# Routing logits taken with the attention output, ranking one step earlier, unrolled steps, split pad writes and early first slots in a mixture-of-experts block

**Profile.** One profiled execution on the slowest core, in us unless ns is written; L12 is line 12 of the kernel. 1 busy time (PEld: TensorE's weight loads), 2 busy tenths in 40 slices (PEclk: granted clock), 3 DMA queues, 4 the chain that ended last, 5 costly groups with the idle time before them and its releaser, 6 DMA issues.

```text
span 358.2 us, 7758 instructions
## 1 busy us (share of the span) xinstructions
PE 272.7 (76%) x1723; PEld 219.2 (61%) x1724; DVE 238.3 (67%) x811; ACT 182.7 (51%) x464; POOL 171.8 (48%) x221
## 2 busy tenths in 40 slices
PE   1988886838296858444499999998999999999500
PEld 0445553515173534311499989998999899989400
DVE  4357886475667637450288878887888788878824
ACT  3446572516173342300167767776777677767300
POOL 4000064707074664771026656665666567656710
PEclk9999998969588965558599999999999999999955
DMA  3998001101010100121222222222222222117059
GB/s 110 343 273 269 21 30 32 52 7 52 7 44 24 55 30 31 53 74 46 54 67 76 62 60 55 66 62 62 58 60 59 59 58 58 54 59 235 31 171 312
DMA packets 31819, 29.83 MB, mean 83 GB/s; under 512 B 4993, under 2 KB 29505, under 8 KB 31665
## 3 DMA queue, kind: packets, MB, share of 16 engines
q1 hardware_dynamic: 24704, 18.38, 18.1%
q0 software_dynamic: 4320, 8.92, 7.6%
q10 hardware_dynamic: 2768, 2.23, 1.9%
HBM read 17.51 MB, written 12.01 MB: 82 GB/s over the span
## 4 chain that ended last, share of the span: by engine, by line
PE 38%; issue 13%; DVE 11%; POOL 7%; DMA 5%; another core or an unknown queue 4%; SPq 3%; ACT 2%; DVEq 1%; POOLq 0%; ACTq 0%
PE bank L674 7%; PE bank L656 6%; PE bank L657 6%; PE bank L658 6%; PE bank L664 5%; POOL result_rows L1213 4%; PE bank L676 3%; DMA w_all<-result_rows 3%; PE bank L644 2%; POOL w_all L1208 2%; SPq L444 1%; PE bank L590 1%; SPq L443 1%; PE bank L550 1%
## 5 line engine op out<-in xcount | busy, mean ns | idle before, releaser
L1189 POOL DMA_INDIRECT sorted_rows<-row_buf,position x64 | 64.8, 1012 | 93.3 <-issue 51.4
L1213 POOL DMA_INDIRECT result_rows<-w_all,xs x71 | 70.9, 999 | 21.1 <-issue 19.9
L590 PE MATMUL bank<-all_ones 128*128 128x512 bf16 x205 | 67.1, 441 | 13.5 <-DMA bkv<-L_conv_bv_dram 7.6
L674 PE MATMUL bank<-w_down,act_hi 128*128 x213 | 59.0, 345 | 1.5 <-ACT y_parts L845 0.8
L1208 POOL TENSOR_TENSOR w_all<-y_parts 128x128 f32<-128x128 f32 x71 | 32.5, 457 | 54.7 <-ACT y_parts L845 53.6
L656 PE MATMUL bank<-w_up,xs_hi 128*128 x142 | 54.9, 386 | 0.0
L1112 DVE TENSOR_TENSOR w_all<-bank,b_all 128x384 f32<-128x384 f32 x71 | 39.5, 557 | 23.0 <-PE bank L658 22.7
L840 ACT ACTIVATE act_hi<-bank 128x384 fp32r<-128x384 f32 x71 | 34.9, 491 | 29.4 <-issue 15.8
L657 PE MATMUL bank<-w_up,xs_lo 128*128 x142 | 48.7, 343 | 0.0
L658 PE MATMUL bank<-w_up,xs_hi 128*128 x142 | 48.5, 342 | 0.0
L676 PE MATMUL bank<-w_down,act_lo 128*128 x213 | 47.6, 224 | 0.0
(11 more groups left out here) (137 smaller groups left out, 431.6 us busy)
## 6 DMA issues: line engine op xcount, KB each, us to landing
xs<-sorted_rows SPq DMA_DIRECT2D x71, 65.0 KB, 1.8
w_all<-result_rows SPq DMA_DIRECT2D x16, 256.0 KB, 4.1
w_all<-L_ffn_W_dram SPq DMA_DIRECT2D x2, 1536.0 KB, 8.7
x_all<-x_dram SPq DMA_DIRECT2D x8, 256.0 KB, 4.3
out_dram<-w_all ACTq DMA_DIRECT2D x8, 256.0 KB, 4.0
w_all<-L_ffn_W_dram SPq DMA_DIRECT2D x3, 512.0 KB, 11.3
b_all<-L_ffn_b_dram SPq DMA_DIRECT2D x1, 1536.0 KB, 9.3
result_rows<-w_all,xs POOLq DMA_INDIRECT x71, 2.3
```

What stands on the lines that cost most here:

```text
L590: nc.tensor.matmul(bank[free_bank][:].rearrange("p (a b) -> p a b", a=4), all_ones[:], all_ones[:].unsqueeze(1).broadcast_to([P, 4, P]), s ...
L674: nc.tensor.matmul(bank[7][:, 0:2 * C], act_hi[s.par][:, k * P:(k + 1) * P], w, start=(k == 0), stop=False)
L1189: nc.gpsimd.indirect_dma_start(out=sorted_rows.ap(), out_offset=bass.IndirectOffsetOnAxis(ap=position[u.par][:, c:c + 1], axis=0), in_=row ...
L1213: nc.gpsimd.indirect_dma_start(out=result_rows.ap(), out_offset=bass.IndirectOffsetOnAxis(ap=xs[s.ring][:].bitcast(I32)[:, DEST:DEST + 1], ...
```

**Starting point.**

- time, median of 3 runs: 361.66 us (361.49 to 361.95)
- time of the profiled execution, and its span: 359.97 us, 358.2 us
- PE busy: 272.7 us (76%)
- DVE busy: 238.3 us (67%)
- ACT busy: 182.7 us (51%)
- POOL busy: 171.8 us (48%)
- granted TensorE clock, mean: 0.883
- first stage, to the last unit's rank: 0 to about 151 us
- from there to the first slot's matmuls: about 151 to 173.7 us
- slots: about 173.7 to 340 us
- results, sum and store: about 340 to 358 us

**Computes.**

```python
# x: 16 images x 16 x 16 pixels x 128 channels = 4096 tokens; 8 experts, top 2, hidden size 384
n = layernorm(x, eps=1e-6)
q, k, v = n @ Wq + bq, n @ Wk + bk, n @ Wv + bv           # 64 columns each
maps, vectors = softmax(k, over tokens of an image), softmax(v, over tokens of an image)
x = x + einsum(vectors, einsum(q, maps)) @ Wr + br        # attention with a residual
t = layernorm(x, eps=1e-5)
logits = t @ Wg                                           # 128 -> 8 experts
top_logits, top_idx = top_k(logits, 2); w = softmax(top_logits)
h, g = t @ W1[e], t @ W3[e] + b3[e]
out = x + sum over the two experts of w * ((silu(h) * g) @ W2[e])
```

**Patch.**

- The gate weights, with their mean over the channels taken out, are multiplied into the attention's output weights at the start, so that attention gives 8 more columns per token, the logits' part from attention; another small matmul on the normalised x gives the part from x. The gap between the two best logits is scaled by the reciprocal standard deviation afterwards. The transposes of the normalised tokens, their copy and the matmul on them are gone, as is VectorE's pass that adds `br` (TensorE now puts `br` into PSUM).
- The expert choice of a unit is made in the same step as its attention, its rank, weights and places in the next one, which is one step earlier than before.
- ScalarE scales the softmax instead of VectorE. The steps are unrolled; within them there are no `keep_busy` matmuls but for eight in each of two early steps.
- The weights of three experts are loaded first and are rounded and split by GpSimd; those of the other five are rounded and split by ScalarE and VectorE during the steps.
- Half of the eight padding blocks are issued from ScalarE's queue. The first eight slots are loaded without waiting for the last unit's scatters where the slots are full without them.
- In the slots, all of `down`'s products with `act_hi` come ahead of those with `act_lo`.

```diff
     SPARE = NS - K * TOK // P
-    LOOPED = NU - 4
+    LOADED_FIRST = 3
+    EARLY = 3
     ROW = P + 2
...
-        def run_units(eng, iteration, first=2):
-
-
-            for i in range(-2, first):
-                iteration(Step(0, i))
-            with eng.Fori(1, 1 + LOOPED // 2) as q:
-                iteration(Step(q, first - 2))
-                iteration(Step(q, first - 1))
-            for i in range(first + LOOPED, NU + 1):
+        def run_units(iteration):
+
+            for i in range(-3, NU + 2):
                 iteration(Step(0, i))
...
+        def pad_region(eng, e):
+            n_rows = eng.value_load(count_i[0:1, e:e + 1], min_val=0, max_val=TOK)
+            eng.dma_start(sorted_rows[ds(n_rows + e * REGION, P), :], pad_rows[:, e, :]).then_inc(pads_in, 16)
...
-            sp.dma_start(w_all[:, :, 0, :], W1.rearrange("e c f -> c e f")).then_inc(expert_in, 16)
-            sp.dma_start(w_all[:, :, 1, :], W3.rearrange("e c f -> c e f")).then_inc(expert_in, 16)
-            for k in range(KF):
-                sp.dma_start(w_all[:, :, 2, k * C:(k + 1) * C],
-                             W2[:, k * P:(k + 1) * P, :].rearrange("e p d -> p e d")).then_inc(expert_in, 16)
-            with sp.Fori(2, NU // 2) as q:
-                load_x(Step(q, 0))
-                load_x(Step(q, 1))
+
+            def load_experts_of(first, last, done):
+                sp.dma_start(w_all[:, first:last, 0, :], W1[first:last].rearrange("e c f -> c e f")).then_inc(done, 16)
+                sp.dma_start(w_all[:, first:last, 1, :], W3[first:last].rearrange("e c f -> c e f")).then_inc(done, 16)
+                for k in range(KF):
+                    sp.dma_start(w_all[:, first:last, 2, k * C:(k + 1) * C],
+                                 W2[first:last, k * P:(k + 1) * P, :].rearrange("e p d -> p e d")).then_inc(done, 16)
+
+            load_experts_of(0, LOADED_FIRST, early_in)
+            for u in range(4, NU):
+                load_x(Step(0, u))
+            load_experts_of(LOADED_FIRST, E, late_in)
...
-            for e in range(E):
-                n_rows = sp.value_load(count_i[0:1, e:e + 1], min_val=0, max_val=TOK)
-                sp.dma_start(sorted_rows[ds(n_rows + e * REGION, P), :], pad_rows[:, e, :]).then_inc(pads_in, 16)
+            for e in range(0, E, 2):
+                pad_region(sp, e)
             sp.wait_ge(table_ready, 1)
 
             def load_rows(q, b):
@@ -450,10 +488,14 @@
                 at_least(sp, y_out[b], q * 16)
                 first = sp.value_load(slot_row[0:1, ds(s, 1)], min_val=0, max_val=E * REGION + (SPARE - 1) * P)
                 if isinstance(s, int) and s == 0:
-
                     sp.wait_ge(pads_in, 16 * (E + SPARE))
-                    for i in range(2):
-                        sp.wait_ge(scattered[i], 16 * SCATTERS * (NU // 2))
+                    sp.wait_ge(scattered[0], 16 * SCATTERS * (NU // 2))
+                if isinstance(s, int) and s < FILLED_FIRST:
+
+                    rows = sp.value_load(rows_needed[0:1, s:s + 1], min_val=ROWS_FILLED, max_val=ROWS_ALL)
+                    wait_in_front(sp, waited_sp, (scattered[1], rows))
+                elif isinstance(s, int) and s == FILLED_FIRST:
+                    sp.wait_ge(scattered[1], ROWS_ALL)
                 sp.dma_start(xs[b][:], sorted_rows[ds(first, P), :]).then_inc(xs_in[b], 16)
...
+            def spread_br(u):
+                at_least(pe, x1_ready, u.n)
+                pe.wait_ge(br_ready, 1)
+                for m in range(2):
+                    nc.tensor.matmul(bank[4 + m][:, 0:2 * CE].rearrange("p (s c) -> p s c", s=2), ones_row[:],
+                                     br_parts[:].unsqueeze(1).broadcast_to([2, 2, CE]), start=True, stop=False)
+
             def attend(u):
                 pe.wait_ge(mix_sb, u.n + 1)
-                at_least(pe, x1_ready, u.n)
                 for t in range(TPU):
                     m, s = t // 2, t % 2
-                    o = bank[4][:, t * C:(t + 1) * C]
+                    o = bank[4 + m][:, s * CE:(s + 1) * CE]
                     last = nc.tensor.matmul(o, probs[u.par][VDIM:P, m, s * P:(s + 1) * P],
-                                            mix[VDIM:P, m * C:(m + 1) * C], start=True, stop=True)
+                                            mix[VDIM:P, m * CE:(m + 1) * CE], start=False, stop=(s == 1))
                 last.then_inc(attn_ps, 1)
 
-            def transpose_tn(u):
-                pe.wait_ge(tn_ready, u.n + 1)
-                at_least(pe, tnt_sb, u.n)
+            def logits_of_x(u):
+
+                at_least(pe, x_logits_sb, u.n)
                 for t in range(TPU):
-                    last = nc.tensor.transpose(bank[5][:, t * P:(t + 1) * P], row_buf[u.par][:, t, 0, 0:C], ident[:])
-                last.then_inc(tnt_ps, 1)
-
-            def route(u):
-                pe.wait_ge(tnt_sb, u.n + 1)
-                at_least(pe, rows_ready, u.n)
-                for t in range(TPU):
-                    last = nc.tensor.matmul(bank[6][:, t * E:(t + 1) * E], tn_t[:, t * P:(t + 1) * P], wg[:],
+                    last = nc.tensor.matmul(bank[6][:, t * E:(t + 1) * E], xn_t[:, t * P:(t + 1) * P], wg_mid[:],
                                             start=True, stop=True)
-                last.then_inc(logits_ps, 1)
+                last.then_inc(x_logits_ps, 1)
...
-            def keep_busy(free_bank, n):
+            def keep_busy(n, o=bank[7]):
 
 
                 for _ in range(n):
-                    nc.tensor.matmul(bank[free_bank][:].rearrange("p (a b) -> p a b", a=4), all_ones[:],
+                    nc.tensor.matmul(o[:].rearrange("p (a b) -> p a b", a=4), all_ones[:],
                                      all_ones[:].unsqueeze(1).broadcast_to([P, 4, P]), start=True, stop=True)
 
             def iteration(i):
 
-                new, old = i.shift(1), i.shift(-1)
-
-                keep_busy(7, 3)
-                if exists(new):
-                    transpose_xn(new)
-                keep_busy(7, 1)
+                later, new, old = i.shift(2), i.shift(1), i.shift(-1)
                 if exists(i):
                     transpose_probs(i)
-                keep_busy(7, 1)
-                if exists(i.shift(-2)):
-                    rank(i.shift(-2))
-
-                keep_busy(6, 1)
+                    spread_br(i)
+                if exists(old):
+                    if old.n == NU - 1:
+                        pe.wait_ge(rows_ready, NU - 1)
+                        count_rows(bank[7][:, E:2 * E], counts_ps)
+                if exists(i):
+                    weigh_tokens(i)
+                if exists(old):
+                    rank(old)
+                if exists(i):
+                    mix_channels(i)
                 if exists(new):
                     project_kv(new)
-                if isinstance(i.n, int) and i.n == -1:
-                    weights_product()
-                keep_busy(6, 2)
-                if exists(i):
-                    weigh_tokens(i)
-                    keep_busy(6, 2)
-                    mix_channels(i)
-                keep_busy(6, 3)
-                if exists(old):
-                    transpose_tn(old)
-                keep_busy(6, 1)
+                    logits_of_x(new)
                 if exists(i):
                     attend(i)
-                keep_busy(6, 3)
-                if exists(old):
-                    route(old)
+                if i.n == -2:
+                    transpose_wq()
+                    transpose_wr()
+                    mean_of_wg()
+                if exists(later):
+                    transpose_xn(later)
+                if i.n == -2:
+                    logits_of_weights()
+                if i.n == -1:
+                    weights_product()
+                if i.n in (-1, 0):
+                    keep_busy(8)
 
             pe.wait_ge(dve_consts, 2)
+            keep_busy(10)
             pe.wait_ge(pool_consts, POOL_CONSTS)
             pe.wait_ge(kv_in, 16 * 4)
-            run_units(pe, iteration)
-            rank(Step(0, NU - 1))
+            run_units(iteration)
 
             pe.wait_ge(rows_ready, NU)
-            nc.tensor.matmul(bank[7][:, 0:E], all_ones[:], seen[:], start=True, stop=True).then_inc(counts_ps, 1)
-
-
+            count_rows(bank[7][:, 0:E], counts_ps)
+
+            keep_busy(24, bank[0])
             pe.wait_ge(table_ready, 1)
-            pe.wait_ge(w_lo_ready, E)
-            keep_busy(7, 24)
+            pe.wait_ge(early_lo_ready, EARLY)
+            pe.wait_ge(w_lo_ready, E - EARLY)
...
             def down(s, e):
 
+                pe.wait_ge(act_hi_ready, s.n + 1)
+                at_least(pe, y_sb, s.n)
+                w = [w_down[:, ds(e, 1), k, :, :].rearrange("p a h c -> p (a h c)") for k in range(KF)]
+                for k in range(KF):
+                    nc.tensor.matmul(bank[7][:, 0:2 * C], act_hi[s.par][:, k * P:(k + 1) * P], w[k],
```

(286 more changed lines are left out.)

117 lines of the change are left out of this document (84 added, 33 removed).

**Estimate beforehand.** The prediction took a chain of small operations across TensorE, ScalarE and VectorE to bound the stage ahead of the slots, with no engine full there. Its terms, 24 + 5 + 9 - 4 = 34 us saved, gave 328 us, range 315 to 343.

**Outcome.** The kernel now needs 4.3% less time.

The changed kernel took 346.03 us (344.13 to 347.62, four runs), against 361.58 us for the kernel before: a ratio of 0.957 (95% interval 0.951 to 0.964). That is faster, but less than half of the forecast 34 us, and outside the range.

What follows compares the result with a forecast made beforehand.

Steps and rivals of the forecast that it cites:

- the first rows come earlier: At the front of the stage ahead of the slots, ranking one step earlier brings the first rows perhaps 5 us forward.
- the padding: Between last rank and first slot's load, two queues halve SyncE's issue of about 18 us, saving 9 us.
- the step of 11.5 us: Ahead of the slots, a shorter chain cuts each step from 14.9 to 11.5 us, saving 24 us over seven.
- The loop's waits: In the steps' chain, most of three unnamed waits, 14.5 us in all, belong to the loop and go with it.
- the clock and the slots' start: A loss of 4 us set against the gains, for a lower clock and a slower start of the slots.
- constants in front of real matmuls: In TensorE's steps, constant matmuls delay real ones; removing them helps shorten the chain, with no separate size given.
- Slots: The slots have a full TensorE and keep their pace.

Runs made afterwards that it cites:

- the reordered kernel: The changed kernel with the same operations, only their order within a step moved on TensorE, ScalarE and VectorE: 341.70 us, ratio 0.940 to the kernel before.
- the reordered kernel with constants: The changed kernel with its operations in the other order and twelve constant matmuls in each step: 352.48 us, ratio 0.969 to the kernel before.

**Why the forecast gain came out less than half.**

**The outcome.** The change made the kernel 15.6 us faster, 361.6 to 346.0, where 34 were forecast. The missing part is one term: shorter steps were to bring 24 us and brought 0.8. In the two profiled executions, 12.4 us apart, the gain lies behind the steps: the last unit's residual is followed by its last rank after 9.0 us instead of 16.3, because choice and rank come one step earlier, and the first slot starts 14.9 us after the last rank instead of 22.5. The first residual came 3.3 us later, and the seven steps between first and last residual took 105.5 us instead of 106.3. The slots' 184.4 us stayed the same. The remaining 3 us of the medians' difference are the spread of single executions, 344.1 to 347.6 us for the changed kernel and 360.0 to 362.0 for the one before.

**Right: the first rows come earlier.** The prediction gave 5 us to ranking one step earlier, at the front. GpSimd's first scatter moved from 46.4 to 42.0 us, 4.4 us; counted over the whole first stage, 7.3 us gained behind the last residual less the 3.3 lost at the start are 4.0. The start lost something first: while GpSimd split the three early experts' weights, VectorE's eight-column operations with two inputs from SBUF took 0.9 to 1.8 us instead of 0.17. The timeline of the changed kernel:

```profile
23.13 1.80 POOL L1331 TENSOR_TENSOR w_up<-w_all,w_up 128x768 fp32r<-128x768 f32 x1
```

```profile
23.22 1.73 DVE L1021 SCALAR_TENSOR_TENSOR rstd<-newton,rough 128x8 f32<-128x8 f32 x1
...
25.82 1.84 DVE L1024 SCALAR_TENSOR_TENSOR shift<-mean_var,rstd 128x8 f32<-128x8 f32 x1
```

The five operations from 21.06 to 27.66 us took 0.84 us at 12.52 to 13.36, ahead of the split. No kernel was run with the split moved away, so what it costs the whole is not measured. The Trainium skill, page "SBUF — State Buffer", section "SBUF: two separate sides", says that a VectorE operation with two SBUF inputs and a GpSimd operation that reads SBUF lock one another out of a shared pair of ports for a whole instruction; the stretched operations agree with it.

**Right, and a little too large: the padding.** The prediction halved some 18 us of padding by a second queue and counted 9 us. The whole way to the first slot became 7.6 us shorter, and with the padding put back on one queue the kernel lost 5.4 us by the ratios (in the profiled executions the way took 20.7 us instead of 14.9). The way is no fixed sum, though: in variants of the changed kernel with the same code there, but other steps ahead of it, it took 10.6, 17.9 and 20.9 us, as the pace of SyncE's queue differed (last section). What the early loads of the first slots are worth was not measured by itself. In the changed kernel the first load was issued at 159.45 us, behind the last scatter at 156.68; in the reordered kernel it went out at 152.45, ahead of the last scatter at 154.50.

**Wrong: the step of 11.5 us.** This one term was to bring 24 of the 34 us. It took some 2 us a step for the unnamed waits and put the rest, over 1 us, at the work taken out, without following what that work held up. The step stayed at 15.1 us, where it had been 15.2, and the runs show a gain and a loss of one size in this:

- *The loop's waits, a gain.* It was assumed that most of the 14.5 us of unnamed waits belong to the loop. The kernel before with only its steps written out took steps of 14.0 instead of 15.2 us and 1.9% less time. So the assumption held for about half: 8 us in the last rank's time, and the unnamed waits of the chain fell from 15.6 to 7.1 us; 6.2 us of them stand in the changed kernel. But they also fell to 6.9 us when only the constant matmuls were taken out and the loop stayed, so that they belong to the loop alone is not shown. The Trainium skill, page "Runtime: NRT & Kernel Launch", section "Instruction fetch mechanics", says that a taken branch breaks the sequential prefetch of instructions and stalls the engine where its target is not in the two pages at hand. The gain from writing the steps out agrees; but waits of that kind stay in kernels that have no loop there, once 8.28 us, and what they wait for was not found.
- *Half clock, a loss.* With the constant matmuls gone the granted clock was 0.63 in the first step and 0.59 falling to 0.50 in the others, the lower level nearly throughout. Twelve constants in each step, put into TensorE's idle time, raised it to about 0.75 and brought the step from 15.1 to 13.8 us. The prediction allowed 4 us in all for the clock and the slots' start; seven steps at 1.2 us make 8.6. In the kernel's time less of it arrived, 3.4 us by the ratios with intervals that overlap (0.948, 0.941 to 0.955, against 0.957, 0.951 to 0.964), as the way to the first slot became 3.0 us longer there.
- *Work taken off where nothing waited for it.* With the clock raised, the changed kernel's step of 13.8 us is nearly that of the kernel before with its steps written out and its constants in place, 14.0. So the removed transposes, copy, logits matmul and VectorE passes, with all else that changed in a step, shortened it by about 0.2 us; this is a difference of two profiled executions. The likely reason, read from the order of the operations and not tested by itself, is that before, they hung beside the chain from one residual to the next. The change moved the expert choice into this chain instead, and ScalarE's `gap_exp`, which waits for it, ahead of the copy of xk that TensorE needs: TensorE stood idle for 2.2 to 2.4 us twice in a step of 16.0. With the same operations in another order, xk first, and about the same half clock, the first six steps took 14.2 us instead of 15.5. The order of three engines was moved at once, so the share of the xk copy is not separated. The kernel's ratio to the kernel before became 0.940 instead of 0.957, but only 1.9 of the 5.8 us between the profiled spans lie in the seven steps; 4.3 lie in the way from the last rank to the first slot.

**Right in sign, cause open: constants in the kernel before.** The prediction said that constants in front of real matmuls cost time. Without them the kernel before was 1.4% faster (0.7 to 2.0%) at half the clock, but the unnamed waits of its chain were shorter by 8.7 us as well, and nothing separates the two. The clock did not matter there: of four such runs two with a mean clock of 0.96 took 355.3 and 355.4 us, and two with 0.78 and 0.79 took 355.7 and 353.1. It mattered in the new order, in which TensorE's products stand behind VectorE's chain.

The 13.8 us are not taken apart further. With the new order and the constants together the first six steps took 15.9 us, against 14.2 with the order alone: the constants stood in front of TensorE's next product (`mix_channels`), whose input xk had been ready for 1.9 us, and unnamed waits of 2.0 to 2.4 us came on top in four steps. That kernel was slower as a whole, 0.969 against 0.940, but 10.3 of the 11.7 us between the profiled spans lie in the way from the last rank to the first slot. An order with constants only in idle time was not tried.

**Slots.** They were to keep their pace, and did: 184.4 us from the first slot's matmul to the end in both, and 182.4 to 185.3 us in the other kernels run. So the new order of products in `down` and the early loads show in nothing behind the first slot that is clear of this spread.

**To carry to other kernels.**

When work is taken out of a software pipeline, follow the chain from one step's result to the same result of the next step, and count only what stands on it; an engine's busy time says nothing of that. Look in each engine's program order for an operation that waits for another engine and stands ahead of one that a third engine needs. Constant matmuls for the clock have to be priced anew with each order: the same twelve took 1.2 us off a step where they filled TensorE's idle time, and in another order the step became 0.7 us longer with them (14.8 to 15.5 over seven steps). And compare stages, not only totals: two kernels that differed in their steps differed most in a stage whose code was the same.

**What was not expected of the hardware.**

SyncE's queue ran slowly while GpSimd's last scatters were on their way. In the kernel before many of its instructions took about 0.7 us each until 165.1 us, 2.5 us after the end of GpSimd's last scatter (161.66 to 162.62), and a third of a microsecond or less afterwards; in the other traces the slow pace ended 1.2 to 2.8 us after that scatter's end. The chain of the kernel before:

```profile
159.46 0.70 SPq L444
...
162.97 0.69 SPq L443
...
165.13 0.33 SPq L444
```

In the changed kernel with twelve constant matmuls in each step the last scatter was issued at 146.98, and the last such instruction of 0.69 us stood at 149.28. Scatters in flight are not enough for the slow pace: in the reordered kernel GpSimd had stood idle for 8.1 us ahead of the last unit's scatters (from 145.13 on), and SyncE's padding went out from 145.5 to 149.7 us at the fast pace beside the first of them. But for one gap of 0.72 us at 150.90, the slow pace ruled from 154.56 to 156.69 only. In the reordered kernel with constants GpSimd's scatters followed one another without a pause from 140.55 to 160.44 us, and the slow pace held from 149.1 to 163.2. This goes with the time from the last rank to the first slot, 10.6 us in the first and 20.9 in the second, and 14.9 and 17.9 in the other two with the same code there. All of this was read from traces and not tested; what sets the pace is open.
